# The last blocks of a graph layer: a narrower last block, its normalisation in halves, additions on another engine

## The edit

In the last block, TensorE's, ScalarE's and VectorE's instructions on `za`, `hi`, `lo`, `pre` and `S` cover 4 x 106 columns instead of 4 x 128. Layer 2 of its second half writes four tiles into four different banks (a bank of `y`, two banks of `za`, one of `pre`), gives a signal per tile, and its squares are taken tile by tile. The reciprocal square roots of the last block are made in two chains of nine, one for each half; between their instructions stand other tile operations, among them y times gamma, in place. The factor rstd and the residual then come in one instruction per tile. GpSimd, whose gathers are over by then, makes x + beta + h of the last block and the final additions of the block before it.

```diff
...
         ACT_RANKS = [place for place in range(UNROLL) if place not in DVE_RANKS]
+        last = Block(NB - 1)
+        def rows_of(b):
+            return LAST_ROWS if b.is_number(NB - 1) else P
+        last_y = [y[2 * last.ring(2) + 1][:, 0:D], za[:, 0, 0:D], za[:, 1, 0:D], pre[0][:, 0:D]]
         block = ctx.enter_context(nc.Block())
...
             store(Block(NB - 2))
-            last = Block(NB - 1)
             to = out[(NB - 1) * BLOCK:nodes, :].rearrange("(p t) d -> p t d", t=TILES)
...
                 s = slice(c * HALF, (c + 1) * HALF)
-                sp.wait_ge(out_done, last.half(c, 1, 1))
+                sp.wait_ge(last_out, (c + 1) * HALF)
                 for rows in LAST_PARTS:
...
+            def last_residual():
+                pool.wait_ge(x_loaded[last.xj], last.x_lap(16, 16))
+                pool.wait_ge(stored[last.j], last.lap(16))
+                nc.gpsimd.tensor_tensor(out=R[last.j][:], in0=X[last.xj][:],
+                                        in1=betas[:].unsqueeze(1).to_broadcast([P, TILES, D]),
+                                        op=ALU.add).then_inc(last_xb, 1)
+                pool.wait_ge(last_xb, 1)
+                pool.wait_ge(h0_done, last.half(1, 1, 1))
+                nc.gpsimd.tensor_tensor(out=R[last.j][:], in0=H0[last.j][:], in1=R[last.j][:],
+                                        op=ALU.add).then_inc(last_r, 1)
+            def result(b, c):
+                pool.wait_ge(t_done, b.half(c, 1, 1))
+                pool.wait_ge(r_done, b.number(1, 1))
+                s = slice(c * HALF, (c + 1) * HALF)
+                nc.gpsimd.tensor_tensor(out=R[b.j][:, s, :], in0=T[c][:], in1=R[b.j][:, s, :],
+                                        op=ALU.add).then_inc(out_done, 1)
+            last_residual()
+            for c in range(2):
+                result(last.plus(-1), c)
...
                 at_least(act, pre_done, b.half(c, 2, -2))
-                nc.scalar.copy(hi[c][:, 0, :], za[:, 0, :])
+                w = slice(0, HALF * rows_of(b))
+                nc.scalar.copy(hi[c][:, 0, w], za[:, 0, w])
                 act.wait_ge(agg_done, b.half(c, 1, 1))
-                nc.scalar.copy(hi[c][:, 1, :], za[:, 1, :]).then_inc(hi_done, 1)
+                nc.scalar.copy(hi[c][:, 1, w], za[:, 1, w]).then_inc(hi_done, 1)
             def silu(b, c):
+                w = slice(0, HALF * rows_of(b))
                 for m in range(2):
...
                     at_least(act, y_done, b.half(c, 1, -1))
-                    nc.scalar.activation(S[c][:, m, :], pre[m][:], ACT.Silu, bias=b1c[:, m:m + 1]).then_inc(silu_done, 1)
+                    nc.scalar.activation(S[c][:, m, w], pre[m][:, w], ACT.Silu,
+                                         bias=b1c[:, m:m + 1]).then_inc(silu_done, 1)
+                    if b.is_number(NB - 1) and c and m == 0:
+                        bias_last()
+            def bias_last():
+                act.wait_ge(t_done, last.half(1, 1, -3))
+                nc.scalar.copy(last_y[0], b2c[:])
+                act.wait_ge(silu_done, last.half(1, 2, 1))
+                nc.scalar.copy(last_y[3], b2c[:])
+                act.wait_ge(za_zeroed, 1)
+                nc.scalar.copy(last_y[1], b2c[:])
+                nc.scalar.copy(last_y[2], b2c[:]).then_inc(biased, 1)
...
                         silu(b, c)
-                    bias(b, c)
+                    if not b.is_number(NB - 1) or not c:
+                        bias(b, c)
             run_blocks(step)
-            for c in range(2):
-                squares(Block(NB - 1), c)
+            squares(last, 0)
+            for t in range(HALF):
+                act.wait_ge(y_tile, t + 1)
+                done = nc.scalar.activation(junk_sq[:, last.ring(2), HALF + t, :], last_y[t], ACT.Square,
+                                            scale=float(D) ** -0.5,
+                                            accum_out=meansq[last.j][:, HALF + t:HALF + t + 1])
+            done.then_inc(squares_done, 1)
...
                 at_least(pe, lo_done, b.half(c))
+                r = rows_of(b)
                 for t in range(HALF):
-                    done = nc.tensor.transpose(za[:, 0, t * P:(t + 1) * P], H0[b.j][:, c * HALF + t, :], ident[:])
+                    done = nc.tensor.transpose(za[:, 0, t * r:(t + 1) * r], H0[b.j][0:r, c * HALF + t, :],
+                                               ident[0:r, 0:r])
                 done.then_inc(turn_done, 1)
...
                 pe.wait_ge(hot_done, b.number(1, 1))
+                r = rows_of(b)
                 for t in range(HALF):
-                    done = nc.tensor.matmul(za[:, 1, t * P:(t + 1) * P], G[b.j][:, c * HALF + t, :],
-                                            HOT[b.j][:, c * HALF + t, :], start=True, stop=True)
+                    done = nc.tensor.matmul(za[:, 1, t * r:(t + 1) * r], G[b.j][:, c * HALF + t, :],
+                                            HOT[b.j][:, c * HALF + t, 0:r], start=True, stop=True)
                 done.then_inc(agg_done, 1)
...
                     pe.wait_ge(w1l_ready, 1)
+                w = slice(0, HALF * rows_of(b))
                 for m in range(2):
...
                     for k in range(2):
-                        nc.tensor.matmul(pre[m][:], w1h[:, k, cols], hi[c][:, k, :], start=(k == 0), stop=False)
-                        nc.tensor.matmul(pre[m][:], w1l[:, k, cols], hi[c][:, k, :], start=False, stop=False)
+                        nc.tensor.matmul(pre[m][:, w], w1h[:, k, cols], hi[c][:, k, w], start=(k == 0), stop=False)
+                        nc.tensor.matmul(pre[m][:, w], w1l[:, k, cols], hi[c][:, k, w], start=False, stop=False)
                     if m == 0:
...
                     for k in range(2):
-                        done = nc.tensor.matmul(pre[m][:], w1h[:, k, cols], lo[c][:, k, :], start=False, stop=(k == 1))
+                        done = nc.tensor.matmul(pre[m][:, w], w1h[:, k, cols], lo[c][:, k, w], start=False, stop=(k == 1))
                     done.then_inc(pre_done, 1)
...
             def layer2(b, c):
-                place = y[2 * b.ring(2) + c]
+                places = [y[2 * b.ring(2) + c][:, t * D:(t + 1) * D] for t in range(HALF)]
+                if b.is_number(NB - 1) and c:
+                    places = last_y
+                r = rows_of(b)
                 if b.is_number(0) and c == 0:
...
                     for m in range(2):
-                        done = nc.tensor.matmul(place[:, t * D:(t + 1) * D], S[c][:, m, t * P:(t + 1) * P],
+                        done = nc.tensor.matmul(places[t][0:r], S[c][:, m, t * r:(t + 1) * r],
                                                 w2c[:, m, :], start=False, stop=True, skip_group_check=True)
-                done.then_inc(y_done, 1)
+                    if b.is_number(NB - 1) and c:
+                        done.then_inc(y_tile, 1)
+                if not b.is_number(NB - 1) or not c:
+                    done.then_inc(y_done, 1)
...
                         layer1(b, c)
+                    if b.is_number(NB - 1) and c:
+                        for w in range(2):
+                            done = nc.tensor.matmul(last_y[1 + w], zeros16[:], zeros16[:], start=True, stop=True)
+                        done.then_inc(za_zeroed, 1)
                     if c:
...
                         statistics(b.plus(1), place - 3)
-                    if b.plus(-2).exists(NB):
+                    if b.plus(-2).exists(NB - 1):
                         if place == 1:
...
                             residual(b.plus(-2))
-                    if b.is_number(NB + 2):
-                        if place == 2:
-                            scale(Block(NB - 2), 1)
-                        if place == 4:
-                            result(Block(NB - 2), 1)
                     dve.wait_ge(small, b.number(SMALLS, count[0]))
...
                 at_least(dve, pre_done, b.half(c, 2, -2))
-                nc.vector.tensor_tensor(out=lo[c][:], in0=za[:], in1=hi[c][:].bitcast(F32),
+                w = slice(0, HALF * rows_of(b))
+                nc.vector.tensor_tensor(out=lo[c][:, :, w], in0=za[:, :, w], in1=hi[c][:, :, w].bitcast(F32),
                                         op=ALU.subtract).then_inc(lo_done, 1)
...
+            def scale_tile(b, c, t):
+                n = TILES + c * HALF + t
+                done = nc.vector.scalar_tensor_tensor(
+                    out=T[c][:, t, :], in0=y[2 * b.ring(2) + c][:, t * D:(t + 1) * D],
+                    scalar=rstd[b.j][:, n:n + 1], in1=gammas[:], op0=ALU.mult, op1=ALU.mult)
+                if t == HALF - 1:
+                    done.then_inc(t_done, 1)
...
                 for t in range(HALF):
-                    n = TILES + c * HALF + t
-                    done = nc.vector.scalar_tensor_tensor(
-                        out=T[c][:, t, :], in0=y[2 * b.ring(2) + c][:, t * D:(t + 1) * D],
```

(65 more changed lines are left out.)

## The program it belongs to

```python
h = jnp.maximum(_layernorm(x, axis=-1), 0.0)
agg = jax.ops.segment_sum(edge_attr, src, num_segments=50000)
g = jnp.concatenate([h, agg], axis=-1)
g = jax.nn.silu(g @ W1 + b1)
g = g @ W2 + b2
mu = jnp.mean(g, axis=-1, keepdims=True)
var = jnp.mean(jnp.square(g - mu), axis=-1, keepdims=True)
g = (g - mu) * jax.lax.rsqrt(var + 1e-5) * gamma + beta
out = x + (g + h)
```

## Where the time went without the edit

| what | value |
|---|---|
| time, median of 3 runs | 782.55 us (781.93 to 782.79) |
| time of the profiled execution | 778.39 us |
| span of the profiled execution | 776.9 us |
| TensorE busy | 714.6 us (92%) |
| VectorE busy | 701.7 us (90%) |
| ScalarE busy | 631.4 us (81%) |
| GpSimd busy | 485.3 us (62%) |
| TensorE's last matmul ends | about 765.7 us |
| VectorE's last instruction ends | about 774.1 us |

### Profiler output for the unedited kernel

The page is one execution under the profiler, slowest core; times in us unless marked ns, Lnnn a source line. Parts: engine busy times, 40 slices in busy tenths (PEclk is TensorE's granted clock), DMA queues, the critical chain, the costliest instruction groups (busy, mean ns, idle before and its releaser), DMA issues.

```text
span 776.9 us, 15277 instructions
## 1 busy us (share of the span) xinstructions
PE 714.6 (92%) x4520; PEld 592.9 (76%) x4520; DVE 701.7 (90%) x2241; ACT 631.4 (81%) x2037; POOL 485.3 (62%) x412
## 2 busy tenths in 40 slices
PE   7999975899999999899999989999999989999994
PEld 2555533788888888788888878888888878888883
DVE  7999995799999898899999998989999889999997
ACT  7999983687878787878787878787878787878893
POOL 3000007677777777677777767777777767777730
PEclk9999996999999999999999999999999999999997
DMA  5000001122423233324242323242323232422112
GB/s 198 1 2 1 2 0 25 47 75 77 130 77 130 84 123 102 103 78 129 76 130 74 130 79 123 78 129 75 131 74 129 95 110 78 130 76 97 47 66 77
DMA packets 28232, 65.81 MB, mean 85 GB/s; under 512 B 8457, under 2 KB 10012, under 8 KB 28148
## 3 DMA queue, kind: packets, MB, share of 16 engines
q1 hardware_dynamic: 15604, 51.90, 19.2%
q0 software_dynamic: 12544, 12.93, 6.9%
HBM read 51.98 MB, written 25.60 MB: 100 GB/s over the span
## 4 chain that ended last, share of the span: by engine, by line
ACT 59%; issue 16%; PE 15%; another core or an unknown queue 6%; DVE 3%; POOL 0%; ACTq 0%; POOLq 0%; DVEq 0%
ACT H L492 15%; ACT junk_rank L458 13%; ACT junk_sq L524 10%; ACT S L507 8%; ACT hi L501 6%; ACT y L516 5%; PE y L647 3%; PE za L609 3%; PE za L618 2%; PE pre L631 2%; PE pre L632 2%; PE pre L636 2%; ACT hi L499 2%; DVE T L914 0%
## 5 line engine op out<-in xcount | busy, mean ns | idle before, releaser
L407 POOL DMA_INDIRECT G<-in_edge_attr_dram,slot_edge x392 | 479.3, 1223 | 260.9 <-issue 115.8
L492 ACT ACTIVATE H<-X,shift,rstd 128x128 f32<-128x128 f32 x392 | 162.2, 500 | 56.3 <-issue 52.9
L647 PEld LDWEIGHTS y<-w2c,S 128*128 128x128 f32 x1568 | 190.0, 192 | 8.4
L647 PE MATMUL y<-w2c,S 128*128 128x128 f32 x1568 | 190.6, 275 | 0.0
L900 DVE TENSOR_TENSOR lo<-za,hi 128x1024 fp32r<-128x1024 f32 x98 | 119.4, 1219 | 63.4 <-ACT hi L501 56.3
L631 PE MATMUL pre<-hi,w1h 128*128 128x512 f32 x392 | 166.7, 425 | 0.7 <-issue 0.7
L632 PE MATMUL pre<-hi,w1l 128*128 128x512 f32 x392 | 157.2, 401 | 0.0
L507 ACT ACTIVATE S<-pre,b1c 128x512 f32<-128x512 f32 x196 | 124.4, 689 | 9.4 <-PE pre L636 4.6
L636 PE MATMUL pre<-lo,w1h 128*128 128x512 f32 x392 | 123.9, 397 | 0.0
L618 PE MATMUL za<-HOT,G 128*128 128x128 f32 x784 | 107.4, 281 | 2.3 <-issue 2.3
L524 ACT ACTIVATE junk_sq<-y 128x128 bf16<-128x128 f32 x392 | 106.3, 313 | 1.9 <-PE y L647 1.9
(11 more groups left out here) (116 smaller groups left out, 976.3 us busy)
## 6 DMA issues: line engine op xcount, KB each, us to landing
X<-in_x_dram SPq DMA_DIRECT2D x48, 512.0 KB
out_dram<-R SPq DMA_DIRECT2D x48, 512.0 KB
G<-in_edge_attr_dram,slot_edge POOLq DMA_INDIRECT x392
X<-in_x_dram SPq DMA_DIRECT2D x1, 424.0 KB
out_dram<-R SPq DMA_DIRECT2D x2, 192.0 KB
w1f<-in_L_gnn_W_dram SPq DMA_DIRECT2D x1, 256.0 KB, 2.8
w2f<-in_L_gnn_W_dram SPq DMA_DIRECT2D x1, 128.0 KB, 2.7
srci<-in_src_dram SPq DMA_DIRECT2D x1, 85.8 KB
```

Of the source, the lines that this page charges most:

```text
L407: nc.gpsimd.indirect_dma_start(G[b.j][:, t, :], None, source, bass.IndirectOffsetOnAxis(ap=slot_edge[:, bass.ds(b.number(TILES, t), 1)], a ...
L492: done = nc.scalar.activation(H0[b.j][:, t, :], X[b.xj][:, t, :], ACT.Relu, bias=shift[b.j][:, t:t + 1], scale=rstd[b.j][:, t:t + 1])
L647: done = nc.tensor.matmul(place[:, t * D:(t + 1) * D], S[c][:, m, t * P:(t + 1) * P], w2c[:, m, :], start=False, stop=True, skip_group_che ...
```

## Expected

TensorE was taken to bound the kernel where the change acts, VectorE to set the end: 771.3 us instead of 774.1 us, the store unchanged at 2.8 us, so -2.8 us. Forecast 779.8 us, 8 in 10 between 778.6 and 781.5 us.

## Timing with the edit

Change in run time: +0.46%.

The change makes the kernel slower: 783.18 us (median of 42 runs, 779.18 to 787.58) against 779.82 us of the kernel before (42 runs, 776.48 to 782.79), a ratio of 1.0046 with a 95% interval from 1.0035 to 1.0057. By that ratio the change costs 3.6 us (the medians lie 3.4 us apart); forecast were -2.8 us. The forecast started from the 782.55 us of three runs; from the 779.82 us of 42 runs, -2.8 us would be 777.0 us. The profiled execution of the changed kernel took 784.6 us, its span is 783.1 us against 776.9 us.

The account below looks back on a forecast made before the run.

Parts of the forecast that it names:

- GpSimd's additions have 10 us or more of slack even at several us each.: Additions moved to GpSimd near the end: their results were said to be due 10 us or more later.
- A collision as the strongest way to a slower kernel: Around 750 us GpSimd's wide additions double several 1.22 us VectorE operations, TensorE waits for lo: 785 us; slower given 0.03.
- The store behind it keeps its 2.8 us.: After VectorE's last instruction, the closing store was to take 2.8 us as before.
- the start of the first chain: VectorE, first half of the last block: that half's squares were to be ready at about 763.8 us.
- TensorE ends 1.3 us earlier: Last block: narrower TensorE work was to end some 1.3 us earlier, after 0.1 us of new zeroing matmuls.
- The matmuls of layer 1: Last block on TensorE: 424 columns cut 17% of a 0.23 us pitch, over 24 matmuls 0.97 us.
- The transposes and edge sums: Last block on TensorE: narrower ones were to save about 0.4 us more.
- VectorE's work from the first chain to the end, 7.5 us: Two chains 1.9 us, 16 tile operations 4.5 us, last four tile results 1.1 us: 7.5 us, ending at 771.3 us.
- The eight multiplications by gamma: VectorE at the end: among the 16 tile operations put between the chains, each taken as 0.28 us.
- a small instruction between two tile operations: VectorE's chains at the end: about 0.1 us each where hidden, 0.2 us where not.
- Two chains in place of one: VectorE at the end: two chains instead of one were to cost it almost 2 us.

## Afterwards

### Why the prediction was wrong

**The main cause.** GpSimd's additions, not TensorE's, ScalarE's or VectorE's new order, made the kernel slower. With all of GpSimd's additions put back on VectorE and the rest of the change kept, the ratio to the kernel before was 0.9987 (0.9969 to 1.0004), against 1.0046 (1.0035 to 1.0057) with them. They cost in three places, read from the profile of the changed kernel:

- Two additions over 128 x 1024 held up two small VectorE instructions, which took 2.35 and 2.25 us instead of 0.17 us: 4.3 us, ahead of lo of the last half, on which TensorE and, by way of the scaling, ScalarE waited.
- Two additions over 128 x 512 held up one small instruction each, 1.12 and 1.17 us instead of 0.15 us: 2.0 us in the chain of the last block's first half, from which VectorE goes without a gap to its end.
- GpSimd's closing drain of 8.6 us began only behind its last addition, and set the end: the span ended 4.3 us after VectorE's last instruction instead of 2.8 us, 1.5 us more.

The sum is 7.7 us. Against it stand the additions' 3.7 us that left VectorE and about 1 us by the rest of the change: a net loss of 3.0 us in the profile's tail (from the first lo of the last block to the end of the span), and 3.6 us in the timed runs.

**"GpSimd's additions have 10 us or more of slack even at several us each."** This is the step that failed: what the additions cost the other engines stood at nothing in the sum. The slack was there. They took 2.4 and 1.26 us, VectorE never waited for their results, and only the store of the block before the last did, which doesn't set the end. But slack of the result says nothing of what the instruction occupies while it runs. The wide additions fell beside VectorE's chain of small instructions, each of which reads and writes SBUF only. In the kernel before with nothing but the wide additions moved, the same two instructions took 2.36 and 2.25 us, and the tail became 1.8 us longer while VectorE had 2.4 us less to do.

**A collision as the strongest way to a slower kernel, given 3 in 100.** The mechanism was named and far underrated. I expected wide instructions to be doubled and a time of 785 us, some 2.5 us above where I started; in fact small ones lost most, and the loss was 3.6 us. An instruction of 0.17 us waits for the rest of GpSimd's instruction just as a wide one does. One hit for each GpSimd instruction was enough. With GpSimd's wide additions moved behind that chain, lo and the scalings, whose first input is in PSUM, ran beside them in 1.03 us and 2.15 us as ever, and two additions from SBUF took 3.17 us instead of 1.28 us. The Trainium skill, "SBUF — State Buffer", section "SBUF: two separate sides", says that VectorE and GpSimd share one pair of ports as an exclusive lock held for a whole instruction, which a VectorE instruction takes if it has two SBUF inputs or runs in a two-port mode. The traces agree: a two-input product (2.25 us instead of 0.17 us) and additions from SBUF waited until GpSimd was through, those with one input in PSUM did not, and a GpSimd addition that began beside one of VectorE's took 3.33 instead of 2.4 us. The instruction that took 2.35 us has one input, in SBUF; by that rule it must have run in a two-port mode, which no run here shows.

**"The store behind it keeps its 2.8 us."** Wrong by 1.5 us: it became 4.3 us, and not by the store. GpSimd's drain takes 8.6 us in each of the kernels, and was hidden only because the last gather was issued some 30 us before the end. Even if nothing had been held up, it would have set the end, at about 775.4 us, 1.5 us and not 2.8 us before 776.9 us. That is an estimate: 763.8 us for the start of the first chain as forecast, then 1.4 us to the second final addition (2.4 us in the changed kernel, less the wait of 1.0 us), 1.3 us for it and 8.9 us to the end. With a write of 0.1 us added on GpSimd when the last results are in, the program ended 8.8 us after it and the ratio went from 0.9987 to 1.0075 (1.0046 to 1.0104).

**TensorE ends 1.3 us earlier.** Masked in the changed kernel, since TensorE waited for lo and for SiLU. Without GpSimd's additions it ended 1.0 us earlier, counted from the first transpose of the last block (17.4 us instead of 18.4 us). The matmuls of layer 1 gave what was forecast: two over 424 columns in a row start 0.20 us apart (764.28 and 764.48 us) instead of 0.23 us, 0.9 us in all. The transposes and edge sums gave 0.2 us instead of 0.4 us. It made no difference to the end, since VectorE had no gap there and came to the last squares 3.8 us after they were ready.

**VectorE's work from the first chain to the end, 7.5 us.** Mis-sized: from 770.51 to 778.83 us it took 8.3 us, of which 2.0 us were waits for GpSimd; the rest, 6.3 us, is less than the 7.5 us that I summed. The eight multiplications by gamma follow on after 0.20 us and not 0.28 us, and a small instruction between two tile operations costs 0.07 us and not 0.1 us. Two chains in place of one were cheaper than forecast.

**Direction and size without the collision.** With GpSimd making only x + beta + h, and only after the chain of small instructions, the kernel's ratio was 0.9963 (0.9949 to 0.9977), 2.9 us faster than before. That this is near the forecast -2.8 us is luck: one wait of 1.9 us is in it, the final additions are on VectorE, its tail in the profile is only 1.4 us shorter than before, and its runs had a higher granted clock than those of the kernel before (0.9785 against 0.9759).

What stays open: with the wide additions merely moved later, the profile's tail was 0.6 us longer than before and the timed ratio 1.0031 (1.0017 to 1.0045), 2.4 us. A lower granted clock in its runs (0.9754 against 0.9774) would account for 0.9 us of that, an estimate from the spread of the kernel before; where the rest lies one profile a kernel can't say.

### What to carry to other kernels

Before work is given to an idle engine, ask what it shares with the busy one while it runs, not only when its result is due; the shortest instructions of a dependent chain lose most, since each may wait for a whole wide instruction of the other. Place such work beside instructions that read PSUM, or leave it where it was. And look for what an engine still does after its last instruction: a late instruction on GpSimd, however small, can set the end of the program.

### What the runs showed of the hardware

- VectorE's wait for GpSimd isn't shown as idle time but as a longer duration: 2.35 us for an instruction of 0.17 us, with no releaser. Busy VectorE rose by 2.0 us as 3.7 us of its work were removed.
- The wait goes by what the instruction reads. Held were a two-input operation over 16 columns (2.25 us), one over 512 columns, and a one-input operation from SBUF to SBUF (2.35 us). Lo and the scalings also write SBUF, and weren't held. A small two-input operation that began 0.01 us before the second GpSimd addition took its 0.17 us.
- GpSimd's closing drain took 8.64 us behind the gathers, 8.63 us behind an addition (9.89 - 1.26) and 8.59 us behind a write (8.69 - 0.10), so in these cases it didn't depend on the last instruction; the program ended 8.8 to 8.9 us after GpSimd's last instruction wherever that was late.
